# One packed number for a tile's experts, and both halves of a pass's scores in a row

### What does this kernel compute?

```python
def reference(x, ctx_1024, ...):
    # cross attention: 16 heads of 16, causal, keys and values from ctx_1024
    x = x + xattn(layernorm(x), ctx_1024, ctx_1024, Wq, bq, Wk, bk, Wv, bv, Wo, bo)
    # attention with ternary weights and 8-bit rows, 16 heads, causal
    x = x + attn(layernorm(x), wq, wk, wv, wo, gq, gk, gv, go)
    # mixture of experts on h = layernorm(x)
    xn = layernorm(h) * gamma + beta
    probs = softmax(xn @ gate_w)
    w, idx = top_k(probs, 2);  w = w / sum(w)
    hid = gelu(xn @ w1[e] + b1[e])            # 256 -> 1024, for each expert e
    return x + h + sum_e cw[e] * (hid @ w2[e] + b2[e])
```

### Which lines change?

The routing computes the expert of all 72 blocks on 72 partitions, and two small matmuls turn them into one row of 18 packed numbers (four bits for each lane) and 72 plain ones. PE, DVE and ACT read one packed number and take it apart with shifts and masks; SP goes on reading plain ones. PE makes both its reads ahead of the hidden transposes; DVE makes its one behind the previous tile's second weight copies. Three GpSimd steps of the routing become two on DVE, and the targets of the scatters are computed behind the first weight copies. In each attention pass the second half of the scores follows the first directly.

```diff
+        def experts_of(engine, j):
+
+            told = engine.value_load(tile_e[0:1, at(j, 1)], min_val=0, max_val=(E - 1) * ((1 << 4 * LANES) - 1) // 15)
+            return [(told >> (4 * b)) & (E - 1) for b in range(LANES)]
...
-            pool.wait_ge(place_ready, 1)
-            weigh(pool.tensor_tensor(choice_1[:, 1], slot_tile[:, 0], slot_tile[:, 1], ALU.subtract))
-            weigh(pool.tensor_scalar(choice_1[:, 1], choice_1[:, 1], 0.0, float(TOK), ALU.is_equal, ALU.mult))
-            weigh(pool.tensor_tensor(choice_1[:, 1], choice_1[:, 1], choice_1[:, 0], ALU.add))
             pool.wait_ge(tile_eq_ready, 1)
...
                 if i < LAST:
                     scores_first(i)
+                    scores_second(i)
                 if 1 <= i <= LAST:
                     probs_transposes(i - 1, 0)
-                if i < LAST:
-                    scores_second(i)
...
             last.then_inc(inverse_done, 1)
+            pe.wait_ge(block_e_ready, 1)
+            pe.matmul(bank_k[0:1, 0:TILES], block_e[0:BLOCKS], lane_place[0:BLOCKS, :], start=True, stop=True)
+            pe.matmul(bank_k[0:1, TILES:TILES + BLOCKS], block_e[0:BLOCKS], ident[0:BLOCKS, 0:BLOCKS], start=True, stop=True).then_inc(packed, 1)
...
-            def up(j):
-                e = pe.value_load(tile_e[0:1, 0, at(j, 1)], min_val=0, max_val=E - 1)
+            def up(j, e):
                 pe.wait_ge(e_tr_copied, j + 1)
...
-            def down(j):
-                e = pe.value_load(tile_e[0:1, 0, at(j, 1)], min_val=0, max_val=E - 1)
+            def down(j, e):
                 after(pe, y_sum, j)
...
                     j = 2 * r + par
+                    down_e = experts_of(pe, j)[0]
+                    if more or par == 0:
+                        up_e = experts_of(pe, j + 1)[0]
                     hidden(j)
                     if more:
                         rows_transposed(j + 2, par, r + 1)
                     if more or par == 0:
-                        up(j + 1)
-                    down(j)
+                        up(j + 1, up_e)
+                    down(j, down_e)
...
                               slot_tile[:].rearrange("p k t -> p (k t)").unsqueeze(2).to_broadcast([P, N, TILES]),
-                              ALU.is_equal).then_inc(tile_eq_ready, 1)
+                              ALU.is_equal)
+
+            link(dve.scalar_tensor_tensor(choice_1[:, 1], slot_tile[:, 0], 0.0, slot_tile[:, 1], ALU.add, ALU.is_equal))
+            dve.scalar_tensor_tensor(choice_1[:, 1], choice_1[:, 1], float(TOK), choice_1[:, 0],
+                                     ALU.mult, ALU.add).then_inc(tile_eq_ready, 1)
...
-            link(dve.tensor_tensor(slot_cmp[:], slot_no[:].unsqueeze(2).to_broadcast([P, TILES, E - 1]),
-                                   ends.to_broadcast([P, TILES, E - 1]), ALU.is_ge))
-            dve.tensor_tensor(block_cmp[:].rearrange("p b j e -> p (b j) e"),
...
-            dve.tensor_copy(tile_e[:], block_f[:]).then_inc(tile_ready, 1)
+            ends = ends_from_0[:, 1:E]
+            link(dve.tensor_scalar(block_cmp[:], ends, block_start[:], None, ALU.is_le))
+            dve.tensor_reduce(block_e[:], block_cmp[:], AX.X, ALU.add).then_inc(block_e_ready, 1)
...
+            dve.wait_ge(packed, 1)
+            dve.tensor_copy(tile_e[:], bank_k[0:1, 0:TILES + BLOCKS]).then_inc(tile_ready, 1)
+
+            def targets():
...
-            def lane_experts(j):
-                return [dve.value_load(tile_e[0:1, b, at(j, 1)], min_val=0, max_val=E - 1) for b in range(1, LANES)]
-
...
+            def tile(j, par, round_, first=False):
+
+                others_ = round_ + par
+                experts = experts_of(dve, j + 2)
+                if not first:
+                    weighted(j - 1, 1 - par, others_ - 1)
+                keep_weight(j + 1, 1 - par, others_)
+                lane_weights(j + 2, 0, experts)
+                hidden(j + 1, 1 - par, others_)
+                rows_transposed(j + 2)
+                lane_weights(j + 2, 1, experts)
+
             dve.wait_ge(tile_ready, 1)
             dve.wait_ge(w_ready, 16 * 16)
-            dve.wait_ge(rows_stored, 16 * 2)
-            experts = lane_experts(0)
+            experts = experts_of(dve, 0)
             lane_weights(0, 0, experts)
+            targets()
             rows_transposed(0)
...
-                    if more:
-                        experts = lane_experts(j + 2)
-                        lane_weights(j + 2, 0, experts)
-                    if more or par == 0:
-                        hidden(j + 1, 1 - par, r + par)
-                    if more:
-                        rows_transposed(j + 2)
-                        lane_weights(j + 2, 1, experts)
-                    weighted(j, par, r)
-                    if more:
-                        keep_weight(j + 2, par, r + 1)
...
             with act.Fori(1, TILES) as j:
-                experts = lane_experts(j)
+                experts = experts_of(act, j)
                 lane_weights(j, 0, experts)
```

More of the change, by code:

```diff
@@ L271, in program @@
         unfilled = reuse(TILES)
[L273 to L280, removed]
+        block_start, lane_place = sb("block_start", [P, 1]), sb("lane_place", [P, TILES])
+        BLOCKS = LANES * TILES
+        block_cmp = reuse(E - 1)
+        block_e = reuse(1)
         slot_no = sb("slot_no", [P, TILES])
-        slot_cmp = in_kb(TILES, 0)
+        slot_cmp = picks[:].rearrange("p k t e -> p (k t e)")[:, 0:TILES * (E - 1)].rearrange("p (j e) -> p j e", e=E - 1)
         slot_e = reuse(TILES)
-        tile_e = sb("tile_e", [P, LANES, TILES], I32)
+        tile_e = sb("tile_e", [1, TILES + BLOCKS], I32)
         xg = reuse(2, ROW)
@@ L327, in program @@
         max_ready, exp_ready, oh_ready, rank_done = (sem(n) for n in ("max_ready", "exp_ready", "oh_ready", "rank_done"))
+        block_e_ready, packed = sem("block_e_ready"), sem("packed")
         tile_ready, cw_ready, source_ready = sem("tile_ready"), sem("cw_ready"), sem("source_ready")
@@ L345, in program @@
         late_logits = bank_s[1][:, 0:(T - EARLY) * E].rearrange("p (t e) -> p t e", e=E)
+        def experts_of(engine, j):
+            told = engine.value_load(tile_e[0:1, at(j, 1)], min_val=0, max_val=(E - 1) * ((1 << 4 * LANES) - 1) // 15)
+            return [(told >> (4 * b)) & (E - 1) for b in range(LANES)]
         block = stack.enter_context(nc.Block())
-        CONSTS, TABLES, HEADS_MADE = 18, 10 + LANES, 9
+        CONSTS, TABLES, HEADS_MADE = 18, 12 + LANES, 9
         @block.sync
@@ L397, in biases @@
             def biases(j, par):
-                experts = [sp.value_load(tile_e[0:1, b, at(j, 1)], min_val=0, max_val=E - 1) for b in range(LANES)]
+                experts = [sp.value_load(tile_e[0:1, at(LANES * j + TILES + b, 1)], min_val=0, max_val=E - 1) for b in range(LANES)]
                 after(sp, h_ready, 2 * (j - 1))
@@ L496, in tables @@
                                 allow_small_or_imprecise_dtypes=True))
+                table(pool.iota(block_start[:], pattern=[[0, 1]], base=0, channel_multiplier=BLOCK,
+                                allow_small_or_imprecise_dtypes=True))
+                table(pool.memset(lane_place[:], 0.0))
                 for b in range(LANES):
-                    table(pool.iota(block_row[:, b, :], pattern=[[P, TILES]], base=BLOCK * b, channel_multiplier=0,
-                                    allow_small_or_imprecise_dtypes=True))
+                    table(pool.affine_select(out=lane_place[:], in_=lane_place[:], compare_op=ALU.not_equal, fill=float(16 ** b),
+                                             base=-b, pattern=[[-LANES, TILES]], channel_multiplier=1))
                 table(pool.iota(slot_no[:], pattern=[[P, TILES]], base=0, channel_multiplier=1,
@@ L1092, in down @@
                     last.then_inc(down_done, 1)
+            first = experts_of(pe, 0)[0]
             rows_transposed(0, 0, 0)
-            up(0)
+            up(0, first)
             rows_transposed(1, 1, 0)
@@ L1441, in _ @@
                                   ALU.is_equal).then_inc(places_ready, 1)
-            ends = ends_from_0[:, 1:E].unsqueeze(1)
-            link(dve.tensor_tensor(slot_cmp[:], slot_no[:].unsqueeze(2).to_broadcast([P, TILES, E - 1]),
-                                   ends.to_broadcast([P, TILES, E - 1]), ALU.is_ge))
-            dve.tensor_tensor(block_cmp[:].rearrange("p b j e -> p (b j) e"),
[L1448 to L1452, removed]
-            dve.tensor_copy(tile_e[:], block_f[:]).then_inc(tile_ready, 1)
+            ends = ends_from_0[:, 1:E]
+            link(dve.tensor_scalar(block_cmp[:], ends, block_start[:], None, ALU.is_le))
+            dve.tensor_reduce(block_e[:], block_cmp[:], AX.X, ALU.add).then_inc(block_e_ready, 1)
             dve.wait_ge(inverse_done, 1)
@@ L1458, in _ @@
             dve.tensor_scalar(source_i[:], source_i[:], TOK - 1, None, ALU.bitwise_and).then_inc(source_ready, 1)
[L1459 to L1462, removed]
```

(55 more changed lines are left out.)

### What does the profiler show before the change?

How to read it: one execution, slowest core, us unless ns; L and a number is a source line. 1 busy time by engine, 2 the same in 40 slices (tenths; PEclk the granted TensorE clock), 3 DMA queues, 4 the chain that set the end, 5 groups by cost and what they waited for, 6 DMA issues and landing times.

```text
span 366.6 us, 11228 instructions
## 1 busy us (share of the span) xinstructions
PE 292.4 (80%) x3606; PEld 179.5 (49%) x3607; DVE 251.8 (69%) x578; ACT 228.3 (62%) x385; POOL 174.8 (48%) x237
## 2 busy tenths in 40 slices
PE   2988879898887786387387999999999999998940
PEld 1775647676575554276122455444444444444520
DVE  2578937796879788857957767676767676767610
ACT  2335775767576778444171778877777777776850
POOL 5127545471828676725631254444444444443352
PEclk9999999999999999765588999999999999999996
DMA  8917049197094210002435244444444443443310
GB/s 228 249 41 232 17 144 288 50 315 267 4 301 160 71 46 4 0 2 73 161 103 129 60 113 108 101 99 101 99 101 99 101 101 100 101 98 88 85 12 1
DMA packets 31436, 40.81 MB, mean 111 GB/s; under 512 B 6886, under 2 KB 26476, under 8 KB 31404
## 3 DMA queue, kind: packets, MB, share of 16 engines
q1 hardware_dynamic: 14812, 19.06, 17.8%
q10 hardware_dynamic: 10544, 16.78, 13.8%
q0 software_dynamic: 6048, 4.55, 8.0%
HBM read 36.13 MB, written 6.85 MB: 117 GB/s over the span
## 4 chain that ended last, share of the span: by engine, by line
DVE 38%; PE 24%; issue 14%; DVEq 10%; ACT 6%; POOL 3%; DMA 2%; ACTq 1%; POOLq 1%; SPq 0%
DVEq L1475 7%; DVE arena L1482 6%; DVE probs L1471 5%; DVE xr L1482 4%; PE score_banks L1060 4%; PE bank_o L855 3%; ACT arena L1550 3%; PE bank_p L704 3%; PE score_banks L796 2%; PE bank_tr L704 2%; PE bank_o L1085 2%; DVE rmax L1146 2%; DVE probs L1153 2%; DVE wproj L1509 1%; DVE wproj L1506 1%
## 5 line engine op out<-in xcount | busy, mean ns | idle before, releaser
L1550 ACT ACTIVATE arena<-w_sb 128x1024 f32 x72 | 72.1, 1053 | 50.0 <-PE bank_o L1090 41.2
L688 POOL DMA_INDIRECT out<-wproj,target_i x36 | 57.8, 1607 | 85.4 <-DVE wproj L1499 43.9
L1482 DVE COPY arena<-w_sb 128x1024 f32 x72 | 47.6, 701 | 43.3 <-PE score_banks L1065 24.3
L1060 PE MATMUL score_banks<-w_sb,wproj 128*32 x144 | 66.7, 606 | 8.2 <-issue 6.4
L1085 PE MATMUL bank_o<-w_sb,pT 128*32 x288 | 65.3, 379 | 2.5 <-ACT x_sb L1550 1.4
L1065 PE MATMUL score_banks<-arena,wproj 128*32 128x512 f32 x288 | 66.8, 606 | 0.0
L1065 PE MATMUL score_banks<-xr,wproj 128*32 128x512 f32 x144 | 66.7, 607 | 0.0
L1090 PE MATMUL bank_o<-arena,pT 128*32 128x256 f32 x576 | 65.4, 379 | 0.0
L1090 PE MATMUL bank_o<-x_sb,pT 128*32 128x256 f32 x288 | 65.3, 379 | 0.0
L704 PE MATMUL bank_p<-ident,probs 128*128 128x128 f32 x272 | 41.7, 285 | 9.5 <-DVE probs L1471 4.1
L1085 PEld LDWEIGHTS bank_o<-w_sb,pT 128*32 128x32 f32 x288 | 31.5, 110 | 33.8 <-issue 13.2
(11 more groups left out here) (232 smaller groups left out, 631.9 us busy)
## 6 DMA issues: line engine op xcount, KB each, us to landing
w_sb<-in_L_ffn_w ACTq DMA_DIRECT2D x15, 1024.0 KB, 7.4
b_rows<-in_L_ffn_b SPq DMA_DIRECT2D x72, 128.0 KB, 2.5
ctx_sb<-in_L_ffn_b SPq DMA_DIRECT2D x72, 32.0 KB
ctx_sb<-in_ctx SPq DMA_DIRECT2D x16, 64.0 KB, 3.7
w_sb<-in_L_ffn_w SPq DMA_DIRECT2D x1, 1024.0 KB, 7.4
rows<-xr SPq DMA_DIRECT2D x1, 792.0 KB, 3.8
out<-x_sb SPq DMA_DIRECT2D x2, 384.0 KB, 2.7
x_sb<-in_x SPq DMA_DIRECT2D x1, 640.0 KB, 6.1
```

The source lines that it names most:

```text
L688: pool.indirect_dma_start(out_rows, bass.IndirectOffsetOnAxis(ap=target_i[:, k, j:j + 1], axis=0), y_sb[:, par, :], None, bounds_check=TOK ...
L1060: pe.matmul(bank_s[half][0:BLOCK, :], xgT[:, k, 0:BLOCK], w1_sb[:, at(e, 1), k, cols].rearrange("p e f -> p (e f)"), start=(k == 0), stop= ...
L1482: last = dve.tensor_copy(w1_lane[b - 1][:, :, cols], w1_sb[:, at(experts[b - 1], 1), :, cols].rearrange("p e k f -> p (e k) f"))
L1550: return act.activation(dst, src, ACT.Copy)
```

### What were the times without the change?

| | before |
|---|---|
| median of three runs | 368.25 us (368.0 to 368.35) |
| profiled execution | 368.39 us, span 366.6 us |
| busy: PE, DVE, ACT, POOL | 80%, 69%, 62%, 48% |
| chain that ended last | DVE 38%, PE 24%, issue 14%, DVEq 10%, ACT 6% |
| DVE weight copies (L1482), 108 of them | 47.6 + 24.6 us |
| ACT weight copies (L1550), 108 of them | 72.1 + 37.7 us |

### What happened to the run time?

The kernel now needs 1.3% less time.

The changed kernel takes 366.13 us (median of 20 runs, 361.76 to 368.25), the kernel before 370.12 us (20 runs beside them); the ratio is 0.987, with a 95% interval of 0.984 to 0.990. The forecast, 353.5 against 368.25 us, was a ratio of 0.960. Faster was right, the size was not. The ratios leave out slower executions, of which the profiled one of the changed kernel is one, so they differ a little from the quotients of the medians.

A forecast was written before the change was run, and what follows sets the result against it. The prediction took DVE to close the expert stage's ring of PE, DVE and ACT. Gains of 10 us in tiles, 1.5 in routing and stage start, and 3 in attention led from 368.25 to 353.5 us, range 346 to 362.

The forecast's parts named there:

- DVE closes the ring, and a read behind weight copies is hidden: Expert stage: DVE, not PE, sets the tile's length; its three reads, some 0.7 us each, leave 2.72 and 2.20 us gaps.
- PE without its 0.37 and 0.53 us would need about 8.3 us: Expert stage: without its waits for hidden rows and ahead of up products, PE needs about 8.3 us a tile.
- That moving PE's reads ahead of the hidden transposes was part of the cure: Expert stage: PE spends 0.53 us ahead of each up product reading its own number; the change removes this.
- 17 tiles at 0.6 us give 10 us: Expert stage: tiles go from about 9.2 to 8.6 us, allowing for PE's register work ahead of the hidden transposes.
- The routing and the start of the stage, 1.5 us: Stage start loses two of three reads in a 2.65 us gap, routing its GpSimd steps: about 1.5 us together.
- The scores in a row, 3 us: Attention: second scores ahead of transposes save 0.4 us each in about half of 16 passes, 3 us.
- The rival, PE's queue unable to hide the register work in its new place: Expert stage: two reads and shifts leave over 2 us of gap per tile, time 378 us; chance of slower 0.06.

### Why was the forecast right in direction and three times too large?

The main cause of the gain is where DVE reads the experts' numbers. Before, DVE read three of them between the small weight work of one tile and the weight copies of the next, and stood still there for 2.72 and 2.20 us in the two tiles looked at; that made DVE the engine that closed the ring of PE, DVE and ACT, the one whose lateness sets the length of a tile. With those reads moved behind the previous weight copies and nothing else changed, the kernel took 358.25 us, a ratio of 0.969 (0.960 to 0.977). The change as it stands gained only 1.3%, since its reads on PE, moved to the top of PE's loop, give back 5.7 of the 10.3 us that DVE's move brings in the expert tiles. Packing isn't what did it: the changed kernel with three plain reads on DVE in the new place took 364.59 us, ratio 0.987 (0.982 to 0.992), as with one packed read. The Trainium skill, page "Perfetto Trace Analysis", section "DVE / Act Engine Instruction", says that the sequencer is free for the next instruction once it has pushed one into the wait queue. The traces agree for the new place: three reads leave no gap between a weight copy of 0.68 us and the operation after it.

Point by point:

- **DVE closes the ring, and a read behind weight copies is hidden: right.** In the two tiles looked at, the idle time ahead of DVE's copies was 2.72 us ("issue") and 2.20 us before and became a wait for PE of 1.89 and 1.45 us.
- **"PE without its 0.37 and 0.53 us would need about 8.3 us" per tile (its waits for DVE's hidden rows and ahead of the up product): right.** With PE's reads back in their old places a tile took 8.25 us.
- **That moving PE's reads ahead of the hidden transposes was part of the cure: this step failed.** The 0.53 us ahead of the up product was taken for the price of PE's read there. It was DVE's lateness once more: with only DVE's reads moved, the same read of PE in the same place costs nothing. The new place costs a gap in every second tile, 0.6 to 0.8 us in six of them, 0.37 us in the first and 0.23 us in the last, 4.7 us in all. Put back, the kernel takes 359.71 us, ratio 0.974 (0.970 to 0.978) against 0.987 for the change. The forecast had allowed 8.6 us a tile for this, and 8.61 were measured; what it missed is that this was a loss with nothing bought for it.
- **"17 tiles at 0.6 us give 10 us": the size failed, through the tile of before.** 9.2 us was read from two tiles late in the stage and taken for all of them. From the second to the last tile the mean before was 8.90 us (142.37 us in 16 steps): twelve steps took 9.11 us on average, but the first three ran at 8.26 to 8.27 us, while DVE still had slack, and the last at 8.25 us. After the change the 16 steps took 137.80 us, so the term was 142.37 - 137.80 = 4.6 us. With PE's reads put back they took 132.04 us, and the term is 10.3 us.
- **The routing and the start of the stage, 1.5 us: 0.7 us.** The routing got shorter by 0.7 us from the last gate products to the experts' numbers (170.15 to 182.17 us before, 175.19 to 186.54 us after, both at half clock), and the wait ahead of the first copies fell from 2.65 to 1.23 us. But the twelve filler matmuls now start behind the packing, and the first row transposes come 4.99 us after the numbers, 4.15 us before. With the scatter targets and more reads ahead of them, the first kept weight, which the third gather waits for, starts 9.3 us after the numbers (186.54 to 195.83), 8.1 us before. From the numbers to the second tile's hidden transposes the kernel before took 23.06 us and the changed one with PE's reads put back 23.05 us; both had some 3 us of half clock there, at about 197 us. In the profile of the changed kernel itself PE was at full clock from 192 us on and the stretch took 21.74 us, but no profile of the kernel before is alike in that.
- **The scores in a row, 3 us: the waits were foreseen, that they turn into time was wrong.** With that edit alone the wait of the maxima shrank by 0.43 to 0.47 us in six passes (1.78 to 1.35 us in one), 2.6 us in all. But the maxima of the fifteenth pass came only 0.65 us sooner, and the time can't be told from no change (ratio 0.998, 0.994 to 1.002). After two of the six shorter waits the next maxima came no sooner (44.74 us against 44.71 before, and 79.65 against 79.45). In nine of the sixteen passes the maxima waited for no scores, before the edit or with it. That it is the later transposes that take the gain back is argued, not shown.
- **The rival, PE's queue unable to hide the register work in its new place: true in part.** It happens at the top of PE's loop alone. The jump alone makes no gap (8.26 us a tile with the reads elsewhere), the two reads alone make none (the tile in the middle of the loop, though it takes some 8.37 us), both together do. Which part could be cut wasn't tried. The price that the forecast gave this rival, 378 us, doesn't follow from its terms: 2 us of gap less 0.9 us removed, in 17 tiles, and 4.5 us gained elsewhere would give about 382 us.

The sum with the terms measured: 4.6 us in the tiles, 0.7 us in the routing, and under 1 us in attention. That is 5.3 to 6.3 us; measured were 1.3%, which is 4.9 us of 370, with an interval of 3.9 to 6.1 us.

One question stays open: whether the change makes long stretches at half clock more frequent. The profile after had 51 us of it, that before 34 us, yet the mean clock of either kernel varies about as widely between runs.

### What carries over to other kernels?

A register read costs what it leaves uncovered: put it behind long work that is already in the engine's queue, and count reads only where nothing covers them. The long work isn't enough by itself, so look for the gap in the trace: PE's two reads at the top of its loop stood behind a long down product and still left up to 0.83 us. When one engine closes a ring, gaps on its neighbours can be the same delay seen again; look at a stretch where that engine had slack (here the first three tiles) before giving such a gap a price of its own. Take the length of a loop step from the whole loop, not from two steps.

### What did the runs show of the hardware that was not expected?

- Two register reads on PE were hidden in the middle of its loop (no gap at 294.84 us) but left 0.6 to 0.8 us at the loop's top in six tiles, where a jump comes ahead of them.
- Three register reads on DVE left it standing for 2.2 to 2.7 us behind the small weight work; behind three weight copies that take 2 us together they left no gap.
- PE's granted clock fell to half in the late attention passes at times that differ from run to run (138 to 156 us in the profiles of the seven kernels), with a mean of 0.918 to 0.945 over 19 runs of one kernel, whose times lie between 367.78 and 374.01 us.
